# Splitting the later loads of a wavelet kernel at row 120

**Profile.** The page is one execution under the profiler, slowest core; times in us unless marked ns, Lnnn a source line. Parts: engine busy times, 40 slices in busy tenths (PEclk is TensorE's granted clock), DMA queues, the critical chain, the costliest instruction groups (busy, mean ns, idle before and its releaser), DMA issues.

```text
span 422.1 us, 14790 instructions; the slowest of 8 cores (413.9 to 422.1 us)
## 1 busy us (share of the span) xinstructions
PE 360.7 (85%) x6116; PEld 348.7 (83%) x6116; DVE 243.2 (58%) x535; ACT 196.2 (46%) x376; POOL 20.3 (5%) x42
## 2 busy tenths in 40 slices
PE   0000999999998989989999988999988989999996
PEld 0000988999998989989889987999988889999996
DVE  2788647997563519976555429876565412333343
ACT  0010066444445595433437694244437496554561
POOL 0000300000000000000000000000000000000000
PEclk9999999999998999999999999999999999999999
DMA  7999999999999979999999999999996473666525
GB/s 203 323 333 340 314 326 332 323 321 344 279 318 317 309 261 297 339 351 300 326 296 263 331 288 304 331 326 324 333 321 223 127 269 116 236 227 235 209 104 200
DMA packets 17922, 119.47 MB, mean 283 GB/s; under 512 B 2496, under 2 KB 3008, under 8 KB 6976
## 3 DMA queue, kind: packets, MB, share of 16 engines
q1 hardware_dynamic: 13392, 86.01, 66.4%
q0 software_dynamic: 4464, 32.51, 18.9%
HBM read 84.95 MB, written 33.55 MB: 281 GB/s over the span
## 4 chain that ended last, share of the span: by engine, by line
PE 79%; SPq 7%; issue 5%; DMA 4%; DVE 3%; ACT 1%; POOL 1%; DVEq 0%; ACTq 0%; POOLq 0%
PE ps_hw L416 51%; PE ps_c L393 27%; DMA masks_sb<-masks 4%; SPq L286 3%; DVE records L526 2%; SPq L288 2%; ACT z L479 1%; SPq L293 1%; PE ps_stat L355 0%; SPq L294 0%; POOL taps_sb L329 0%; DVE resid L657 0%; DVE z L640 0%; PE ps_stat L370 0%; POOL taps_sb L326 0%
## 5 line engine op out<-in xcount | busy, mean ns | idle before, releaser
L416 PE MATMUL ps_hw<-m_hw,z 128*64 128x112 f32 (+1 forms) x3212 | 241.4, 266 | 9.2 <-issue 8.7
L416 PEld LDWEIGHTS ps_hw<-m_hw,z 128*64 128x64 f32 (+1 forms) x3212 | 224.3, 153 | 15.5 <-issue 10.8
L479 ACT ACTIVATE z<-ps_c 64x448 f32<-64x448 f32 (+1 forms) x310 | 157.1, 507 | 156.2 <-PE ps_c L393 152.3
L657 DVE TENSOR_TENSOR resid<-ps_hw,resid 128x496 f32<-128x496 f32 (+2 forms) x160 | 99.2, 620 | 147.3 <-PE ps_hw L416 145.4
L393 PE MATMUL ps_c<-mc_full,x_ring 115*64 115x96 f32 x2816 | 142.4, 247 | 6.9 <-issue 3.7
L393 PEld LDWEIGHTS ps_c<-mc_full,x_ring 115*64 115x64 f32 x2816 | 129.9, 137 | 11.7 <-issue 10.4
L526 DVE BATCH_NORM_STATS2 records<-x_ring 128x6 f32<-128x512 f32 (+1 forms) x192 | 113.8, 636 | 11.0 <-DMA x_ring<-x 10.8
L347 POOL DMA_DIRECT2D out<-resid x31 | 16.7, 537 | 346.4 <-DVE resid L661 346.4
L355 PE MATMUL ps_stat<-shares,ones 128*128 128x18 f32 (+1 forms) x16 | 3.3, 290 | 29.8 <-DVE shares L568 29.8
L355 PEld LDWEIGHTS ps_stat<-shares,ones 128*128 128x128 f32 x16 | 2.8, 222 | 30.3 <-issue 29.8
L424 PE MATMUL ps_hw<-ones 128*128 128x128 f32 x64 | 10.5, 341 | 10.8 <-DVE records L526 10.8
(11 more groups left out here) (27 smaller groups left out, 23.9 us busy)
## 6 DMA issues: line engine op xcount, KB each, us to landing
resid<-resid_in SPq DMA_DIRECT2D x32, 1024.0 KB, 15.6
out<-resid POOLq DMA_DIRECT2D x31, 1024.0 KB, 11.6
x_ring<-x SPq DMA_DIRECT2D x18, 1408.0 KB, 12.9
x_ring<-x SPq DMA_DIRECT2D x6, 896.0 KB, 11.0
x_ring<-x SPq DMA_DIRECT2D x8, 640.0 KB, 20.0
x_extra<-extra SPq DMA_DIRECT2D x4, 1200.0 KB, 19.1
x_ring<-x SPq DMA_DIRECT2D x6, 768.0 KB, 18.6
x_ring<-x SPq DMA_DIRECT2D x8, 512.0 KB, 17.4
```

Of the source, the lines that this page charges most:

```text
L416: mm = nc.tensor.matmul(ps_hw[g % BANKS_HW][at:at + step, i * OWN:i * OWN + N1], z[:, FIRST[j] + i, at:at + step], m_hw[:, (n + 1) % 2, :] ...
L479: ins = nc.scalar.activation(to[:, :, q, :], src[q * 64:q * 64 + 64, 0:n * CO].rearrange("p (n c) -> p n c", c=CO), ACT.Copy)
L657: ins = nc.vector.tensor_tensor(r, src[:, 0:size], r, ALU.add)
```

**Timings so far.**

| what | before |
|---|---|
| time, median of 3 runs | 424.85 us (422.59 to 425.99) |
| span of the profiled execution, slowest core | 422.1 us |
| spans of the eight cores | 413.9 to 422.1 us |
| TensorE busy (matmuls) | 360.7 us, 85% |
| VectorE busy | 243.2 us, 58% |
| ScalarE busy | 196.2 us, 46% |
| moved by DMA | 119.47 MB, mean 283 GB/s |
| granted TensorE clock, mean of the core | 0.992 |

**Reference program.**

```python
def _recon_axis(s, w, h0, h1, axis):   # halves s, w of one axis: wrap, upsample by 2, filter
    L = h0.shape[0]
    P = (L - 2) // 2 + 1
    x = jnp.moveaxis(jnp.stack([s, w]), axis + 1, -1)
    N = x.shape[-1]
    x = jnp.concatenate([x[..., N - P:], x], axis=-1)[..., 1:]
    up = jnp.stack([jnp.zeros_like(x), x], axis=-1).reshape(x.shape[:-1] + (-1,))
    up = jnp.pad(up, [(0, 0)] * (up.ndim - 1) + [(0, 1)])
    return jnp.moveaxis(_corr_valid(up[0], h0) + _corr_valid(up[1], h1), -1, axis)

def _gn(v, G=32, eps=1e-5):
    g = v.reshape(B_, H_, W_, G, C_ // G)
    m, s = mean(g, axis=(1, 2, 4)), var(g, axis=(1, 2, 4))
    return ((g - m) / jnp.sqrt(s + eps)).reshape(v.shape)

out = _gn(x)
for axis in range(1, x.ndim):
    s, w = jnp.split(out, 2, axis=axis)
    out = _recon_axis(s, w, h0, h1, axis)
return x + out
```

**Modification.** Every load of a later batch, of later `x_extra`, and of all residuals becomes two transfers on the same queue, rows 0 to 119 and rows 120 to 127 of the same buffer, both counting on the semaphore that the single transfer counted on. The waits count 32 for such a load where they counted 16. The loads of the first batch and the stores stay as they are.

```diff
--- before.py
+++ after.py
@@ -70,6 +70,7 @@
 FRONT_PIECES = 3
 BEHIND = ((), (), (), (0,), (1, 2, 3, 4))
 BANKS_C, BANKS_HW = 3, 4
+CUT = 120
 assert TILES == sum(WIDTHS) and max(WIDTHS) * OWN + N1 - OWN <= 512 and SHORT == [4, 9] and PT == 22 * P
 
 
@@ -244,6 +245,10 @@
             b, r = divmod(g, STRIPS * RANGES)
             return (b, r % 2, r // 2) if r < 2 * RANGES else (b, *divmod(r, RANGES))
 
+        def x_count(v):
+
+            return 16 * (v // RING + 1) + 16 * sum(w >= UNITS for w in range(v % RING, v + 1, RING))
+
         def hw_count(b, n, j):
             return (b * STRIPS + n) * RANGES + j + 1
 
@@ -251,32 +256,39 @@
 
         @block.sync
         def _(sp):
+            def load_parts(to, src, loaded):
+
+                sp.dma_start(to[0:CUT], src[0:CUT]).then_inc(loaded, 16)
+                sp.dma_start(to[CUT:P], src[CUT:P]).then_inc(loaded, 16)
+
             def load_x(v):
                 if v >= RING:
 
                     sp.wait_ge(c_done, c_count(*divmod(v - RING, UNITS), RANGES - 1))
                 at = PRODUCT0[FRONT_RANGES] * P if v >= RING and v % UNITS in FRONT else 0
-                sp.dma_start(x_ring[v % RING][:, at:], x[v // UNITS, v % UNITS, :, at:]).then_inc(x_loaded[v % RING], 16)
+                load_parts(x_ring[v % RING][:, at:], x[v // UNITS, v % UNITS, :, at:], x_loaded[v % RING])
 
             def load_front(v):
 
                 sp.wait_ge(c_done, c_count(*divmod(v - RING, UNITS), FRONT_RANGES - 1))
                 at = PRODUCT0[FRONT_RANGES] * P
-                sp.dma_start(x_ring[v % RING][:, 0:at], x[v // UNITS, v % UNITS, :, 0:at]
-                             ).then_inc(front_loaded[v % UNITS], 16)
+                load_parts(x_ring[v % RING][:, 0:at], x[v // UNITS, v % UNITS, :, 0:at], front_loaded[v % UNITS])
 
             def load_extra(b):
                 if b >= 1:
 
                     sp.wait_ge(extra_used, b)
-                sp.dma_start(x_extra[:, :], extra[b]).then_inc(extra_loaded, 16)
+                if b:
+                    load_parts(x_extra[:, :], extra[b], extra_loaded)
+                else:
+                    sp.dma_start(x_extra[:, :], extra[b]).then_inc(extra_loaded, 16)
 
             def load_resid(v):
                 s = v % RS
                 if v >= RS:
 
                     sp.wait_ge(stored[s], 16 * (v // RS))
-                sp.dma_start(resid[s][:, :], resid_in[v // UNITS, v % UNITS]).then_inc(resid_loaded[s], 16)
+                load_parts(resid[s][:, :], resid_in[v // UNITS, v % UNITS], resid_loaded[s])
 
             for v in range(UNITS):
 
@@ -375,8 +387,8 @@
                 v = b * UNITS + k
                 if j == 0:
                     if b and k in FRONT:
-                        pe.wait_ge(front_loaded[k], 16 * b)
-                    pe.wait_ge(x_loaded[v % RING], 16 * (v // RING + 1))
+                        pe.wait_ge(front_loaded[k], 32 * b)
+                    pe.wait_ge(x_loaded[v % RING], x_count(v))
                     if k == 0:
                         pe.wait_ge(mc_ready, b + 1)
                 g = c_count(b, k, j) - 1
@@ -535,9 +547,9 @@
                 if piece in parts[:-1]:
                     dve.wait_ge(part_loaded[v, parts[parts.index(piece) + 1]], 16)
                 if v >= UNITS and u in FRONT and piece == 0:
-                    dve.wait_ge(front_loaded[u], 16 * (v // UNITS))
+                    dve.wait_ge(front_loaded[u], 32 * (v // UNITS))
                 if piece == (FRONT_PIECES if v >= UNITS and u in FRONT else (parts or [0])[-1]):
-                    dve.wait_ge(x_loaded[v % RING], 16 * (v // RING + 1))
+                    dve.wait_ge(x_loaded[v % RING], x_count(v))
                 if piece == 1:
 
                     short = tiles[:, :].rearrange("p (q n) -> p q n", n=P)[:, SHORT[0]:SHORT[1] + 1:SHORT[1] - SHORT[0], :]
@@ -547,7 +559,7 @@
                     ins.then_inc(recorded, 1)
 
             def extra_stats(b):
-                dve.wait_ge(extra_loaded, 16 * (b + 1))
+                dve.wait_ge(extra_loaded, 16 + 32 * b)
                 for n in range(RE):
                     ins = record(RA + RB + n, x_extra[:, n * 2 * NE:(n + 1) * 2 * NE])
                 ins.then_inc(extra_used, 1)
@@ -644,7 +656,7 @@
             def add_range(b, n, j):
                 v = b * UNITS + n
                 if j == 0:
-                    dve.wait_ge(resid_loaded[v % RS], 16 * (v // RS + 1))
+                    dve.wait_ge(resid_loaded[v % RS], 32 * (v // RS + 1))
                 g = hw_count(b, n, j) - 1
 
                 dve.wait_ge(hw_done, g + 1)
```

**Effect.** Run time went up by 10.5%.

The changed kernel takes 468.45 us (466.82 to 469.34) where the kernel before took 423.93 us in the same comparison: a ratio of 1.1047, 95% interval [1.0996, 1.1097], or 44.5 us more. The profiled execution shows the same, 465.3 us against 422.1 us on the slowest core. Ratios and intervals are of fast runs alone, medians of all runs; of the seven runs of the kernel before that stand beside the cuts at 112 two were slow, and without them their median is 422.45 us, not 423.91.

A forecast was written before the change was run, and what follows sets the result against it. The prediction took TensorE to bound the kernel after the front stage. From 424.85 us it took 8 us of issue gaps and added zero for the extra issues, giving about 417 us, range 409 to 429.

The forecast's parts named there:

- TensorE sets the end, no matmul waits for a load: After the front stage TensorE bounds the kernel: busy 42.72 of 44 us from 156 us, despite a DMA share of 1.00.
- One engine carries no later load: Later loads: 120 rows go eight to an engine on fifteen engines, the last eight on eight, leaving one engine free.
- The gaps are late instructions, and the freed engine removes 8 us of them: TensorE's 11.8 us of issue gaps, 53 to 345 us, are late instructions; if their packets use the freed engine, 8 us goes.
- Nine rows instead of eight, some 10 us when it bites, 435 us: Over 290 us of loading, eight fuller engines cost up to 24 us; some 10 us starves TensorE; slower by over 1%: 0.21.
- More issues on SyncE cost nothing: Roughly 70 more issues lie on SyncE's queue, off the path, and were priced at zero.

**Why the prediction was wrong.**

**The main cause.** The change took the kernel from 423.93 to 468.45 us because each load was cut into blocks of neighbouring rows, and such blocks are written into SBUF more slowly. With the same two transfers of 64 rows and the same packets, even and odd rows took 422.33 us (kernel before: 421.1) and rows 0 to 63 and 64 to 127 took 444.27 us, one time each. Reading even and odd rows but writing blocks took 450.87 us against 426.79, the same ratio as the two halves. Where the last 16 rows go as two transfers of eight, blocks (112, 8 and 8 rows) took 462.15 us and strided pieces 436.48. In engine time, that is what the load packets took on all 16 DMA engines, the 86.01 MB cost 4484 us before, 4471 us as even and odd rows, 5064 us as two halves, 5048 us in the change.

The Trainium skill, "SBUF — State Buffer", section "Door 1: The DMA port swizzle (why `[64,N]` ≈ `[32,N]`)", says that a transfer's rate depends on how many of 16 SBUF ports its rows reach. By its table rows 120 to 127 reach two ports, 112 to 127 four, 0 to 63 eight, and the even rows all 16. The runs agree in part: cuts with a piece within few ports were slow (+28 us with rows 112 to 127 apart, +23 us at row 64), and even and odd rows, each half over all ports, were free. But rows 0 to 119 reach all 16 by the same table, and where they were loaded alone, from 86 to 120 us, the core moved 260 GB/s instead of 310, though no longer less than before from 200 us on. So the ports of a piece are not the whole account. No run here measures a single port, and no trace shows which engine writes which row.

**"TensorE sets the end, no matmul waits for a load": right before, but without room.** The DMA engines' share was already 1.00 from 156 to 200 us, at 324 GB/s. Once the loads ran at 291 GB/s there, TensorE fell from 42.72 to 35.05 us busy of 44. Over the run VectorE waited 79.1 us for units instead of 10.8, and DMA rose from 4% to 47% of the chain that ended last. The forecast counted the saturated share as a threat in one scenario only, not as the first thing the change touches.

**"One engine carries no later load": fits.** A cut load has 151 packets where a whole one had 144. That is 128 rows and 23 completions, 15 and 8, where a whole load had 16.

**"The gaps are late instructions, and the freed engine removes 8 us of them": the second half failed.** The forecast took TensorE's idle gaps with no visible releaser for instructions that arrive late, and took 8 us off (from 425 to 417 us) for the DMA engine that the change leaves without later loads. These gaps were 12.4 us over the whole run before and 12.2 us after, and 8.1 + 7.4 = 15.5 us with rows 0 to 119 loaded alone. That they are late instructions the traces bear out: before, each of the ten gaps of 0.3 us or more ended 1.1 to 1.6 us after a packet of the instruction queue q8 had landed, though these packets come some 7 us apart. The gaps also recur at the same places of the program: ahead of the same matmul, number 1556, TensorE stood idle for 1.08 us before, 1.48 us in the change, 2.85 us with rows 0 to 119 alone and 2.55 us with even and odd rows. But the packets came no faster: one took 1.07 us on average before, 1.20 us in the change and 1.17 us with rows 0 to 119 alone. Which engines carry them, and so whether the freed one was among them, stays open.

**"Nine rows instead of eight, some 10 us when it bites, 435 us": the forecast's way to slower was sized too small, and for want of a term.** It priced rows by their number alone; what it lacked is that a piece's choice of rows decides its speed. With the share even, a cut at row 112 still lost 28.3 us (452.25 against 423.91). The uneven share itself was not measured alone: with strided pieces it came with 5.1 us (436.48 against 431.36, intervals that just overlap), with blocks, splitting a 16-row piece into two of eight, with 9.9 us (462.15 against 452.25), each time with one more transfer per load.

**"More issues on SyncE cost nothing": held for one more per load.** Even and odd rows have as many transfers as the change and took, one time, 1.2 us more than the median before, less than the spread of the runs (419.76 to 424.13). It need not hold for more: four strided pieces per load cost 9.5 us (431.36 against 421.82), from causes that were not separated.

**What is not settled.** The change is 6.3 us slower than the cut into 112, 8 and 8 rows and 16.2 us slower than the cut into 112 and 16, and no run took that apart. Some of the loss also goes with the clock: in the change TensorE's granted clock was 0.90 of full speed on average from 86 to 120 us, where it was busy 27.34 of 34 us, and 1.00 before, where it was busy 33.77; over the run its matmuls took 368.6 us instead of 360.7. The waits came first: from 53 to 86 us, at a granted clock of 1.00 in both, it was busy 26.83 of 33 us instead of 31.82. How much of the loss the clock adds was not separated.

**What to carry to other kernels.**

Leave a load whole over its 128 rows; if it must be cut by rows, stride the pieces over all of them, since pieces of neighbouring rows made the same bytes cost 13% more engine time here. Keep the rows per engine equal too: the uneven variants were slower, though never with the share alone changed. Before changing the shape of a load, look at the DMA share of the stretch where it runs: here it was 1.00, and slower packets reached TensorE, which had not waited for a load before. Knowing what a gap waits for is not knowing how to shorten the wait: price its removal only once a run has shown that it can be moved.

**What the runs showed of the hardware that was not expected.**

- The slowness of a block is on the written side: with the reads of the free cut and the writes of the slow one, 53 to 86 us moved 246 GB/s, against 313 GB/s when written to even and odd rows.
- Two transfers by columns, each over all 128 rows, were not free: 432.84 us against 421.1, with 22752 packets on the load queue where the even and odd cut has 14432 and takes 422.33 us. Whether the halved packets are the reason was not tried.
- A DMA share near 1 says little of the rate: from 53 to 86 us it was 0.96 in the change and 1.01 in the cut at row 112, at 244 and 253 GB/s, where the kernel before had 1.00 at 323 GB/s.
- TensorE's idle gaps without a visible releaser ended 1.1 to 1.6 us after an instruction packet landed, in the kernel before as in the change, and the packets were no faster in the change (1.20 us on average against 1.07).
